# Third edge pass of a graph network: stages of a chunk four turns apart instead of five, and their order in a turn

## What was changed

Every stage behind the first ones comes one turn earlier: the scatter's source is ready four turns after the load instead of five. On ScalarE `root` moves into the turn of its `stats` and to the head of the turn, and `second_soft` comes behind `first_soft`. On VectorE `stats` moves from the end of the turn to the second place, behind `message`, and `fill_back` moves behind `rectify1` and `scales`. The order of TensorE's stages stays. The bodies of the stages, their waits and the buffers are not touched.

```diff
-                piped(sp, (load, 0), (load_keys, 3))
+                piped(sp, (load, 0), (load_keys, 2))
...
-                piped(pe, (dedupe, 5), (filter1, 0), (turn_rows, 3), (filter2, 1), (turn_back, 4))
+                piped(pe, (dedupe, 4), (filter1, 0), (turn_rows, 2), (filter2, 1), (turn_back, 3))
...
-                piped(act, (second_soft, 2), (root, 1), (first_soft, 0), (normalise, 2), (summed, 5))
+                piped(act, (root, 0), (first_soft, 0), (second_soft, 1), (normalise, 1), (summed, 4))
...
-                piped_out((message, 5), (rectify2, 3), (fill_back, 4), (rectify1, 1), (scales, 2), (compare, 4), (stats, 0))
+                piped_out((message, 4), (stats, 0), (rectify2, 2), (rectify1, 1), (scales, 1), (fill_back, 3), (compare, 3))
```

## The computation

```python
def _L3_gnn_ref(nodes, edges, edges_i, W1, b1, W2, b2):
    LOG2 = float(np.log(2.0))
    def ssp(x):
        return jax.nn.softplus(x) - LOG2
    starts = edges_i[:, 0]
    ends = edges_i[:, 1]
    filt = ssp(edges @ W1 + b1)
    filt = ssp(filt @ W2 + b2)
    msgs = nodes[ends] * filt
    return nodes.at[starts].add(msgs)
...
edge_index_t = jnp.stack([src, dst], axis=1)
x = _layernorm(x + _L3_gnn_ref(x, edge_attr_64, edge_index_t, W1, b1, W2, b2), axis=-1)
```

## Baseline

| | us |
|---|---|
| median of 3 runs | 6217.81 (6207.93 to 6226.52) |
| profiled execution, its time | 6209.63 |
| profiled execution, its span | 6208.0 |
| first start and last start of a scatter (L1821) | 4929.8 and 5689.6 |

### Profiler output for the unedited kernel

How to read it: one execution, slowest core, us unless ns; L and a number is a source line. 1 busy time by engine, 2 the same in 40 slices (tenths; PEclk the granted TensorE clock), 3 DMA queues, 4 the chain that set the end, 5 groups by cost and what they waited for, 6 DMA issues and landing times. The chain is left out here.

```text
span 6208.0 us, 116548 instructions
## 1 busy us (share of the span) xinstructions
PE 4614.5 (74%) x19211; PEld 2977.6 (48%) x19211; DVE 4738.9 (76%) x12988; ACT 3140.8 (51%) x7268; POOL 4019.7 (65%) x3943
## 2 busy tenths in 40 slices
PE   1999200099989997888788788887999766774776
PEld 0777200056656665555555566664555444442222
DVE  3999765588867776888788788887888776663777
ACT  0444343333335554444344477772222588884777
POOL 1777576577766665775776555555555387887776
PEclk9999655555556665555555577778999898886888
DMA  4666599944457786776677699986666566665887
GB/s 127 175 177 174 159 202 179 167 100 101 101 137 196 198 202 163 199 197 180 176 198 195 202 305 305 303 299 179 196 196 196 134 125 118 119 119 120 259 263 232
DMA packets 1069121, 1144.32 MB, mean 184 GB/s; under 512 B 146098, under 2 KB 773654, under 8 KB 1068575
## 3 DMA queue, kind: packets, MB, share of 16 engines
q1 hardware_dynamic: 490756, 614.37, 33.4%
q0 software_dynamic: 169344, 257.95, 23.7%
q10 hardware_dynamic: 408896, 270.82, 13.7%
HBM read 765.34 MB, written 391.32 MB: 186 GB/s over the span
## 5 line engine op out<-in xcount | busy, mean ns | idle before, releaser
L354 POOL DMA_INDIRECT gat<-t_h,pos_i x1176 | 1132.8, 963 | 590.8 <-issue 307.7
L1197 PE MATMUL ps<-gcn_w,scn 128*128 128x128 f32 x3136 | 1177.2, 478 | 119.7 <-DVE scn L1327 108.8
L1197 PEld LDWEIGHTS ps<-gcn_w,scn 128*128 128x128 f32 x3136 | 778.5, 304 | 345.5 <-issue 196.3
L1821 POOL DMA_INDIRECT t_acc<-dev,sidx x392 | 613.0, 1564 | 231.8 <-issue 95.4
L1265 ACT ACTIVATE res<-ps,ndst 128x128 f32<-128x128 f32 x1568 | 447.5, 369 | 503.0 <-PE ps L1199 499.2
L354 POOL DMA_INDIRECT gat<-t_x1e,dpt_i x392 | 370.1, 944 | 334.0 <-DVE lrg L1561 202.5
L354 POOL DMA_INDIRECT gat<-t_res,pos_i x392 | 369.7, 943 | 295.6 <-PE ps L1659 169.3
L1327 DVE TENSOR_TENSOR_SCAN scn<-mask,scn,ps 128x512 f32<-128x512 f32 (+1 forms) x388 | 495.9, 1278 | 72.4 <-DVE ps L1323 68.2
L354 POOL DMA_INDIRECT gat<-t_agg,endp_i x392 | 380.2, 970 | 197.0 <-issue 112.5
L1175 PE MATMUL ps<-ident,sml 128*4 128x128 f32 x196 | 57.5, 396 | 593.0 <-DVE pos_i L1305 592.5
L2076 PE MATMUL ps<-lrg,ident 128*128 128x512 f32 x588 | 349.5, 743 | 194.5 <-ACT dev L2157 139.5
(11 more groups left out here) (285 smaller groups left out, 11227.1 us busy)
## 6 DMA issues: line engine op xcount, KB each, us to landing
t_h<-res ACTq DMA_DIRECT2D x392, 256.0 KB
lrg<-t_h SPq DMA_DIRECT2D x392, 256.0 KB
t_acc<-zer SPq DMA_DIRECT2D x294, 256.0 KB
brd<-r_ns SPq DMA_DIRECT2D x294, 256.0 KB
lrg<-t_acc SPq DMA_DIRECT2D x294, 256.0 KB
lrg<-e_src SPq DMA_DIRECT2D x196, 256.0 KB, 5.5
t_res<-dev ACTq DMA_DIRECT2D x196, 256.0 KB
lrg<-t_res SPq DMA_DIRECT2D x196, 256.0 KB
```

The lines of the kernel that those rows point to most:

```text
L354: pool.indirect_dma_start(gat[:, c.lap, t, 0:width], None, table, bass.IndirectOffsetOnAxis(ap=index[:, at:at + 1], axis=0))\
L1197: pe.matmul(ps[4 + slot][:, t * P:(t + 1) * P], scn[:, slot, t * P:(t + 1) * P], gcn_w[:, l, :], start=True, stop=False)
L1821: pool.indirect_dma_start(t_acc[lane], bass.IndirectOffsetOnAxis(ap=sidx[:, at:at + 1], axis=0), summed_rows[:, k % RING, t, :], None, com ...
```

## Measured

The kernel now needs 2.2% more time.

The changed kernel takes 6351.34 us, median of five runs (6337.83 to 6358.09), against 6209.46 us before (6206.06 to 6226.52). The ratio is 1.0219, with a 95% interval of 1.0201 to 1.0237: 142 us slower.

The account below looks back on a forecast made before the run. GpSimd's scatters bound the kernel at 7.81 us per four; the new 8.6 us loop adds 0.8 us over some 94 turns, +75 us, less 8 us of lead-in: about +68 us, 6286 us, range 6245 to 6340 us.

Parts of the forecast that it names:

- The bound before: GpSimd's scatters bound the pass before the change: 154 take 300.6 us with idle time, 7.81 us for four.
- The loop: Most of VectorE's turn, then turn_rows, filter2, turn_back on TensorE: 8.0 us at high clock, 9.5 at low, 8.6 weighted.
- VectorE's part: All of VectorE's busy 5.2 us a turn but compare (0.69 us) is in the loop: 4.5 us, before hand-overs.
- four hand-overs: Waits inside stats and scales, to TensorE and back, about 0.15 us each, estimated at 0.6 us together.
- ScalarE's work: On ScalarE, its work was forecast to fit beside the loop; no size given.
- TensorE's part, by the share of slow turns: Turn_rows to turn_back takes 4.46 us in one turn, 2.88 in the next; clock 0.80, four turns in ten slow.
- The lead-in: Before the first scatter, the change takes away one turn, about 8 us.
- The other side: Clock stays high, hand-overs overlap, loop below 7.81 us, scatters set the pace: 6210 us; chance of within 0.3% 0.08.

## Afterwards

### Why the prediction was right on the mechanism and wrong on the size

**The main cause.** The time rose by 142 us because VectorE's order puts the backward fill of the gathered rows (fill_back, L2024) behind the moments, both rectifications and the scales. TensorE's turn_rows waits for that fill, the second filter product and turn_back stand behind turn_rows, and VectorE's next message waits for turn_back. So about 5 us of VectorE's turn and 3.4 to 4.5 us of TensorE's follow each other, and four scatters take 9.41 us where they took 7.81 us before. The same stages of TensorE took 3.2 us on average before the change and take 4.1 us with it, at a granted clock of 0.60 where it was 0.82. With only VectorE's new order put into the kernel before, at its old lags, the kernel took 6356 us (the kernel before 6215 us beside it). With only fill_back moved forward in the changed kernel it took 6229 us, and with only the second filter product put ahead of turn_rows it took 6219 us.

**The bound before: right.** The forecast took the scatters as the bound, at 7.81 us for four. In both kernels in which the loop was cut, the turn returned to 7.87 and 7.82 us, and no further.

**The loop: right, and its length at the low clock too.** The forecast named every stage of it and summed it to 8.0 us at TensorE's high clock and 9.5 us at the low one. VectorE's part with all four hand-overs was put at 5.1 us and measured 5.2 us. A turn with a granted clock of 0.54 took 9.54 us where the sum gives 9.4 us, and one with 0.85 took 8.78 us where it gives 8.5 us. The 8.0 us were not a loop at the high clock, though. Their 2.88 us for TensorE came from a turn whose turn_rows still ran at the low level (1.04 us for four matmuls, where 0.63 us is the high one). At the high level the same stages took 2.47 us in the kernel before. With VectorE's 5.2 us that makes 7.7 us, an estimate, as no turn of the changed kernel ran wholly at the high level. By that estimate the loop stays just below the 7.81 us of the scatters when the clock is high, so the low clock decides what it costs. ScalarE's work did fit beside the loop, as forecast: it waited 78.8 us for TensorE's filter products over 65 softplus stages.

**TensorE's part, by the share of slow turns: the step that failed.** The forecast took the granted clock of the kernel before, 0.80, so that four turns in ten were slow, TensorE's part 3.5 us and the loop 8.6 us. Measured, TensorE's part was 4.12 us in the mean of 32 turns and the loop 9.32 us, so this one term holds 0.6 of the missing 0.7 us. Between 5200 and 5500 us the clock went from 0.82 to 0.60 with the change. As the two levels are 1.0 and 0.5 of full speed (2.4 and 1.2 GHz), 0.60 means that TensorE spent 8 parts of the time in 10 at the low one (1.0 - 0.8 x 0.5 = 0.60). With that share the same sum gives 8.0 + 0.8 x 1.5 = 9.2 us a turn, and (9.2 - 7.81) x 94 = 131 us, where the forecast had 75 us and the measurement 137 us. The clock was taken as a given of the kernel, but it went with the loop: 0.60 in both kernels with the full loop, 0.82 in the kernel before and in both kernels with the loop cut. What in the loop lowers it is open. The Trainium skill, in "TensorE: Matmul & The Clock Gate", section "Part 1: The HAM clock gate", says that "the default state is throttled, and activity releases the throttle". By that rule, a loop that spreads the same matmuls over a longer turn can lower its own clock. By the count of matmuls the direction agrees: with 1037 of them in 300 us the clock was 0.82, with 870 it was 0.60. By idle time it does not: TensorE was without a matmul for 87 of the 300 us before and for 62 us in the slower kernel. And when half of a filter product was computed twice in TensorE's idle time (918 matmuls in 300 us), the clock stayed at 0.59 and the kernel took 6382 us. So what would bring the clock back inside the loop was not shown.

**The lead-in: wrong, and small.** The forecast gave 8 us back for one turn less ahead of the first scatter. From the first load to the first scatter it was 38.5 us before, 42.3 us after, and 40.4 and 38.1 us with four turns of lag and the loop cut. The first turns do not hold all stages, so a turn in the lead-in is not a full turn. That the first chunk's own chain of results sets when its scatter can start is the likely reason; no run tested it.

**The other side.** The forecast's strongest other case was that the scatters would go on setting the pace, at 6210 us. That is nearly what the change gives once the loop is cut (6219 and 6229 us, against 6215 us for the kernel before beside them), so the shorter lags by themselves gained nothing measurable here.

### What to carry to other kernels

In a software pipeline, the order of the stages within a turn can matter more than the lags: here it made the whole loss at either set of lags. Walk from each stage to what it waits for, along the order of each engine, until you are back at the start: the sum of one such round, divided by the turns it spans (here one), is a floor for the turn, whatever the busy shares say. A producer that another engine waits for in the same turn belongs early in its engine's turn, and work that nobody waits for belongs behind it. Sum such a loop once with all matmuls at the high clock and once at the low one. Do not weigh the two by the clock of the kernel before, because the loop can change the clock: here the sum at the low clock alone, 9.5 us, was nearer to the measured 9.4 us than the weighted 8.6 us. This is one case, not a rule.

### What the runs showed of the hardware

In this pass the granted clock was part of the effect of the change and not a background to it. An edit that adds no work and takes none away moved it from 0.82 to 0.60 over 300 us, and TensorE's busy share rose from 71% to 79% while its count of matmuls fell from 1037 to 870. The slower kernel was also the one with less idle time on TensorE, 62 us instead of 87 us. So a rising busy share of TensorE can mean that it does less.

The loop through two engines showed up as falling busy shares on all engines but TensorE (VectorE 67% to 55%, ScalarE 81% to 68%, GpSimd 80% to 67%), and as one wait that comes in every turn, here 3.8 us on average before message.
